# A graph and LSTM layer on one core: the hidden state of each LSTM step is first stored at half scale by one vector instruction, and its two fp16 parts for the matrix product are made from it afterwards

## The chip, the cores and the metric

The kernel runs on one core of a Trainium2 chip. The metric is the device time of one execution in microseconds (us); less is better. Engines are called TensorE (PE in the rows, its weight loads PEld), VectorE (DVE), ScalarE (ACT), GpSimd (POOL) and SyncE (SP). A "q" behind an engine's name (DVEq, PEldq) stands for what its sequencer does by itself: register operations, waits, branches.

## The reference, cut to what matters

6250 nodes with 256 features. A graph layer (gather and sum of 100,000 edges, a two-layer network, batch normalisation) and a linear-attention layer are added to x, and then an LSTM runs over the 6250 nodes as one sequence, with batch 1. Only the LSTM matters here:

```python
x_proj = einsum('btd,gd->btg', x, W_ih) + b_ih + b_hh
def step(carry, xp):
    h, c = carry
    gates = xp + h @ W_hh.T
    i, f, g, o = split(gates, 4, axis=-1)
    c = sigmoid(f) * c + sigmoid(i) * tanh(g)
    h = sigmoid(o) * tanh(c)
    return (h, c), h
```

Behind it, logits of the states choose which states enter a prefix sum and a suffix sum, and the result is added to x.

## The kernel before

The program is a row of stages, each with all engines' instruction streams written by hand and joined by semaphores. A normalisation, the gather and scatter of the edges together with the attention layer, the graph network, the second normalisation, then the LSTM, then the stage that forms the output. The LSTM stage takes most of the span; `steps` writes ten steps per pass of its loop (625 passes, NI), two blocks of B = 5 steps, and every engine has a loop of its own.

The 256 hidden numbers of a state lie on 128 partitions in KD = 2 halves, k = 0 and 1. To keep nearly fp32 accuracy with fp16 products, the weights (`whh`, `wih`) and the state are each held as two fp16 parts: a first part, and the rest that the first leaves. The state is held scaled by 2^14 (H_EXP); RAISE is 2^13, since sigmoid(o) is formed as (1 + tanh(o/2))/2, and so the scaled state is RAISE times (tanh(o/2) + 1) tanh(c).

One LSTM step t goes like this.

- TensorE, `body` in the tensor stream: 12 products with the rest of the weights and the first part of the state (`rest_of_weights`), 12 with the first part of the weights and both parts of the state (`weights`, two columns), both for the gates i, f, g; then 12 for the output gate (`output_gates`). All have a moving operand of one or two columns; each is a weight load and a matmul, and a helper records them all on L1420. The six products of `rest_of_weights(.., 0)` wait for `h1_ready[0]`, the next six for `h1_ready[1]`; `weights(0, 0)`, the 13th product on, waits for `h2_ready[0]`; `weights(0, 1)`, the 16th on, waits for `h2_ready[1]`, and its last product, the 18th, releases VectorE with `ifg_made[0]`; the 24th releases it with `ifg_made[1]`. Behind the 36 products stand those that project the next block's inputs, some 10 a step.
- VectorE, `body` in the vector stream, for k = 0 and then 1 each time: `sum_gates` (L1536), `new_cell` (L1540, a multiply-reduce and the read of its accumulator), `state1` (L1551) and `state2` (L1556).
- ScalarE: the tanh of the three gates of k = 0, of k = 1, of both output gates, and of the cell of k = 0 and of k = 1 (L1498, L1503, L1507).

`state1` is a scan over two elements: from the start value RAISE it forms (o + 1)·RAISE and then that times tanh(c), and writes the fp16 result, the first part, to `hp[.., 3]`. `state2` does the same scan again and subtracts the first part at its second element; the result, the rest, goes to `hp[.., 2]`. `state1(k)` waits for the tanh of the cell (`tc_ready[k]`); `state2(k)` waits for `h1_ready[k]`, which `state1(k)` releases. VectorE's order is state1(0), state1(1), state2(0), state2(1).

In the first step of a block (s == 0) `state1` also waits for the transfer that stores the block's old states (`h_out`). SyncE sends 5 states at a time to U, from elements 2 and 3 of `hp`. The weights are split once, in the gather stage: `split_weights` (L521, L522) has eight units of 512 columns, four of them for `whh`.

Of the kernel before, what the change touches and what calls it, by code (L numbers as in the profile page):

```python
# [26 lines left out]
F16 = mybir.dt.float16  # L27
# [27 lines left out]
NI = NB // 2  # L55
PARTS = 2
H_EXP, X_EXP, W_EXP = 14, 10, 10
RAISE = float(1 << H_EXP - 1)
TINY = 1e-30
LN_EPS = 1e-5  # L60
# [38 lines left out]
def gps_layer_kernel(nc, x, src, dst, gnn_eps, gW1, gb1, gW2, gb2, gamma, beta, w_qkv, b_qkv,  # L99
# [14 lines left out]
    with top, stage, nc.allow_non_contiguous_dma(reason="vectors of 256 numbers, loaded once"):  # L114
        def sem(name):
            return top.enter_context(nc.semaphore(name))
# [156 lines left out]
        with ExitStack() as st:  # L273
# [243 lines left out]
            def split_weights(dve, u):  # L517
                w, k, half = weight_unit(u)
                parts = [(whh, wih)[w][:, p, k, half * 512:(half + 1) * 512] for p in range(PARTS)]
                dve.wait_ge(w_scaled, u + 1)  # L520
                chained(nc.vector.tensor_scalar(parts[0], wT[:, u % 2, :], w_scale[:, w:w + 1], None, ALU.mult))  # L521
                nc.vector.scalar_tensor_tensor(out=parts[1], in0=wT[:, u % 2, :], scalar=w_scale[:, w:w + 1], in1=parts[0],  # L522
                                               op0=ALU.mult, op1=ALU.subtract).then_inc(w_split, 1)
                dve.wait_ge(w_split, u + 1)

            def split_biases(dve):
# [816 lines left out]
        with ExitStack() as st:  # L1343
# [4 lines left out]
            opening = sb("opening", [128, 2], F16, st)  # L1348
# [4 lines left out]
            o_tc = [gates[:, k, 6:8] for k in range(KD)]  # L1353
            o_all = gates[:, :, 6]
# [4 lines left out]
            def pair(name):  # L1359
                return [sem(f"{name}{k}") for k in range(KD)]  # L1360

            lstm0, hp0, tanh0, tanh_loaded = sem("lstm0"), sem("hp0"), sem("tanh0"), sem("tanh_loaded")
# [19 lines left out]
            @block.sync  # L1382
            def _(sp):
                for b in range(2):
                    sp.dma_start(xs_[:, b].rearrange("p c k t -> p (c k t)"), x2_d[:, b * XW:(b + 1) * XW])\
                      .then_inc(xs_in[b], 16)
                with sp.Fori(0, NI, 1) as i:
                    for b in range(2):
                        sp.wait_ge(x_proj, 2 * i + b + 1)
                        sp.sem_inc(sp_turn)  # L1390
                        sp.dma_start(xs_[:, b].rearrange("p c k t -> p (c k t)"),
                                     x2_d[:, bass.ds((2 * i + b + 2) * XW, XW)]).then_inc(xs_in[b], 16)
                        for k in range(KD):
                            sp.wait_ge(h2_ready[k], (2 * i + b + 1) * B)
# [27 lines left out]
            @block.tensor  # L1422
            def _(pe):
                pe.wait_ge(lstm0, 1)
                pe.wait_ge(xs_in[0], 16)
                for m in projection(0):
                    last = matmul(*m)
                last.then_inc(x_proj, 1)
                per_step = -(-(3 * KD * (1 + PARTS * KD) + KD * (1 + 3 * KD)) // B)
                state = {}  # L1430

                def body(t, i, b, s):
                    if s == 0:
# [4 lines left out]
                    def product(to, p, k, g, m, at):  # L1438
                        cols = slice((KD * g + m) * 128, (KD * g + m + 1) * 128)
                        return matmul(to, whh[:, p, k, cols], hp[:, before, k, at], False)  # L1440

                    FIRST, REST, BOTH = slice(3, 4), slice(2, 3), slice(2, 4)

                    def rest_of_weights(m, k):
                        for g in range(3):
                            product(gi[m][b][:, s, g, 0:1], 1, k, g, m, FIRST)

                    def weights(m, k):
                        for g in range(3):
                            last = product(gi[m][b][:, s, g, :], 0, k, g, m, BOTH)  # L1450
                        return last

                    def output_gates():
                        for m in range(KD):
                            to = go[b][:, s, m:m + 1]
                            for k in range(KD):
                                product(to, 1, k, 3, m, FIRST)
                                product(to, 0, k, 3, m, FIRST)
                                last = product(to, 0, k, 3, m, REST)
                        return last  # L1460

                    if due(t):
                        pe.wait_ge(h1_ready[0], t)
                    rest_of_weights(0, 0)
                    rest_of_weights(1, 0)
                    if due(t):
                        pe.wait_ge(h1_ready[1], t)
                    rest_of_weights(0, 1)
                    rest_of_weights(1, 1)
                    if due(t):  # L1470
                        pe.wait_ge(h2_ready[0], t)
                    weights(0, 0)
                    if due(t):
                        pe.wait_ge(h2_ready[1], t)
# [12 lines left out]
                steps(pe, body)  # L1487

            @block.scalar
            def _(act):  # L1490
# [3 lines left out]
                def body(t, i, b, s):  # L1494
# [5 lines left out]

                    def tanh_o():
                        act.wait_ge(o_made_, t + 1)
                        nc.scalar.activation(o_all, go[b][:, s], ACT.Tanh, scale=down).then_inc(o_act, 1)  # L1503

                    def tanh_cell(k):
                        act.wait_ge(c_ready[k], t + 1)
                        nc.scalar.activation(o_tc[k][:, 1:2], gates[:, k, 5:6], ACT.Tanh).then_inc(tc_ready[k], 1)  # L1507

                    tanh_gates(0)
                    tanh_gates(1)  # L1510
# [9 lines left out]
            def _(dve):  # L1520
# [4 lines left out]
                nc.vector.memset(opening[:, 0:1], -RAISE)  # L1525
                nc.vector.memset(opening[:, 1:2], 0.0)
                nc.vector.memset(hp[:], 0.0).then_inc(hp0, 1)
                dve.wait_ge(hp0, 1)
                nc.vector.memset(hp[:, :, :, 1:2], -RAISE).then_inc(lstm0, 1)
                dve.wait_ge(lstm0, 1)  # L1530
                def body(t, i, b, s):
                    at = b * B + s

                    def sum_gates(k):
# [9 lines left out]
                            scale=0.5, scalar=0.0, op0=ALU.mult, op1=ALU.add,  # L1544
                            accum_out=gates[:, k, 5:6]).then_inc(c_ready[k], 1)

                    def state1(k):
                        dve.wait_ge(tc_ready[k], t + 1)
                        if s == 0 and due(16 * i):
                            dve.wait_ge(h_out[b], 16 * i)  # L1550
                        nc.vector.tensor_tensor_scan(hp[:, at, k, 2:4], o_tc[k], opening[:], RAISE, ALU.mult,  # L1551
                                                     ALU.subtract).then_inc(h1_ready[k], 1)

                    def state2(k):
                        dve.wait_ge(h1_ready[k], t + 1)
# [12 lines left out]
                steps(dve, body)  # L1568

# [230 lines left out]
```

## Time and profile before

| | us |
|---|---|
| median of 3 runs | 14175.89 |
| lowest, highest | 14171.85, 14179.95 |
| the profiled execution, its own time | 14171.85 |
| its span | 14170.1 |
| LSTM stage, from about 3010 to 14010 us of the span | about 11000 |

An execution's span runs from its first to its last recorded instruction, and 1.75 us lie around it. Durations in the rows are of this one execution. A matmul is recorded some 165 ns long, since it is pipelined: what counts is how far apart matmuls start. A busy share of an engine therefore does not say that it is the bound.

### The profile page before, as it was taken

The numbers are of one execution on the slowest core, as the hardware profiler recorded it, in microseconds if no ns is written. First come the engines' busy times: TensorE is split into PE (matmuls) and PEld (weight loads), VectorE is DVE, ScalarE is ACT, GpSimd is POOL, SyncE is SP. The second block draws the span as 40 slices with busy tenths as digits, with TensorE's granted clock in tenths as the row PEclk, the third lists the DMA queues.
The fourth block names the chain that finished last, engine by engine and source line by source line (L and its number), as shares of the span: only waits on it lengthen the run. The fifth ranks groups of instructions, "written<-read, shape, count | busy, mean of one in ns | idle before, by whom it ended". The sixth has DMA issues, their size and how long they took to land. (4 is left out here: it accounts for less than half of the span.)

```text
span 14170.1 us, 721250 instructions
## 1 busy us (share of the span) xinstructions
PE 10067.7 (71%) x285273; PEld 9140.3 (65%) x285273; DVE 8619.6 (61%) x65379; ACT 5365.7 (38%) x32393; POOL 2071.4 (15%) x1598
## 2 busy tenths in 40 slices
PE   3444444777777777777777777777777777777776
PEld 2333333667777777777777777777777777777775
DVE  4444222266666666666666666666666666666667
ACT  1111111244444444444444444444444444444443
POOL 5888788300000000000000000000000000000000
PEclk8666777855555555555555555555555555555556
DMA  6555555400000000000000000000000000000001
GB/s 165 89 91 89 81 83 83 94 21 1 1 1 1 1 1 1 1 1 1 1 1 1 1 1 1 1 1 1 1 1 1 1 1 1 1 1 1 1 1 19
DMA packets 2057504, 301.47 MB, mean 21 GB/s; under 512 B 1894943, under 2 KB 2013747, under 8 KB 2056843
## 3 DMA queue, kind: packets, MB, share of 16 engines
q0 software_dynamic: 150048, 204.90, 8.8%
q1 hardware_dynamic: 1896678, 91.09, 8.0%
q10 hardware_dynamic: 10742, 5.06, 0.1%
q8 instruction: 16, 0.26, 0.0%
q14 instruction: 20, 0.16, 0.0%
HBM read 153.07 MB, written 141.27 MB: 21 GB/s over the span
## 5 line engine op out<-in xcount | busy, mean ns | idle before, releaser
L1420 PE MATMUL bank<-hp,whh 128*128 128x1 f16 (+1 forms) x225000 | 7010.9, 166 | 2500.6 <-DVE hp L1551 2500.6
L1420 PEld LDWEIGHTS bank<-hp,whh 128*128 128x128 f16 x225000 | 6499.5, 104 | 3044.1 <-DVE hp L1551 3043.5
L1498 ACT ACTIVATE gates<-bank 128x3 f32<-128x3 f32 x12500 | 2088.7, 174 | 6169.0 <-DVE bank L1536 6169.0
L1536 DVE TENSOR_REDUCE bank<-bank 128x3 f32<-128x6 f32 x12500 | 2077.5, 172 | 2394.7 <-PE bank L1420 2394.7
L1551 DVE TENSOR_TENSOR_SCAN hp<-gates,opening 128x2 f16<-128x2 f32 x12500 | 1979.6, 163 | 741.9 <-ACT gates L1507 125.2
L1420 PE MATMUL bank<-xsteps,wih 128*128 128x10 f16 (+1 forms) x45036 | 2331.0, 170 | 0.0
L1540 DVE CUSTOM_DVE_ANT_1 uv<-gates 128x4 f32<-128x4 f32 x12500 | 2023.4, 163 | 503.3 <-ACT gates L1498 0.2
L1507 ACT ACTIVATE gates<-gates 128x1 f32<-128x1 f32 x12500 | 2269.5, 203 | 0.0
L1420 PEld LDWEIGHTS bank<-xsteps,wih 128*128 128x128 f16 x45036 | 1917.6, 104 | 0.0
L1556 DVE TENSOR_TENSOR_SCAN hp<-gates,hp 128x2 f16<-128x2 f32 x12500 | 1760.9, 161 | 0.0
L1627 POOL TENSOR_TENSOR U<-U (+1 forms) x25 | 27.4, 1135 | 11360.6 <-POOLq L1570 11360.6
L1420 PE MATMUL bank<-ones,gbias 128*128 128x5 bf16 x10008 | 1551.1, 168 | 7.6 <-DMA xsteps<-x_d 7.6
L383 POOL DMA_INDIRECT acc_d<-sums,target x782 | 1268.2, 1622 | 251.3 <-issue 210.0
L405 PE MATMUL bank<-rows,equal 128*128 128x256 f32 x1564 | 691.8, 620 | 783.7 <-DMA rows<-xn_d,staged_i 744.4
L1503 ACT ACTIVATE gates<-bank 128x2 f32<-128x2 f32 x6250 | 1087.5, 174 | 0.0
L405 PEld LDWEIGHTS bank<-rows,equal 128*128 128x128 f32 x1564 | 481.0, 322 | 931.0 <-issue 829.9
L1420 PEld LDWEIGHTS bank<-ones,gbias 128*128 128x128 bf16 x10008 | 1040.8, 104 | 8.0 <-issue 8.0
L1540 DVE DVE_READ_ACCUMULATOR2_ANT gates<- 128x1 f32 x12500 | 1035.5, 83 | 0.0
L416 ACT ACTIVATE sums<-bank 128x512 f32<-128x512 f32 x391 | 212.1, 594 | 1586.4 <-PE bank L405 1586.4
L358 POOL DMA_INDIRECT rows<-xn_d,staged_i x782 | 774.5, 990 | 248.2 <-issue 215.6
L455 DVE TENSOR_TENSOR target<-dstf,move 128x4 int32<-128x4 f32 x196 | 32.1, 164 | 878.3 <-DMA acc_d<-sums,target 873.3
L642 PE MATMUL bank<-kvn 125*128 125x128 f32 x200 | 61.1, 461 | 483.6 <-DVE kvn L748 474.1
(179 smaller groups left out, 3189.9 us busy)
## 6 DMA issues: line engine op xcount, KB each, us to landing
xsteps<-x_d SPq DMA_DIRECT2D x1252, 5.0 KB, 1.8
U<-hp SPq DMA_DIRECT2D x1250, 5.0 KB, 2.5
acc_d<-zero SPq DMA_DIRECT2D x30, 640.0 KB, 15.5
ht<-acc_d SPq DMA_DIRECT2D x75, 224.0 KB
rows<-xn_d,staged_i POOLq DMA_INDIRECT x782
acc_d<-sums,target POOLq DMA_INDIRECT x782, 3.8
xi<-xn_d SPq DMA_DIRECT2D x50, 125.0 KB
xi<-in_x SPq DMA_DIRECT2D x50, 125.0 KB
```

The source lines that it names most:

```text
L358: pool.indirect_dma_start(out=rows[0:P, g, j, :], out_offset=None, in_=xn_d, in_offset=bass.IndirectOffsetOnAxis(ap=staged_i[0:P, g, 0, j: ...
L383: pool.indirect_dma_start(out=acc_d[a], out_offset=bass.IndirectOffsetOnAxis(ap=target[0:P, g, j:j + 1], axis=0), in_=sums[0:P, g, j, :], ...
L405: last = nc.tensor.matmul(prod[j // 2][0:P, j % 2, :], equal[0:P, g, j, 0:P], rows[0:P, g, j, :], start=True, stop=True)
L416: nc.scalar.activation(sums[0:P, g, 2 * m:2 * m + 2, :], prod[m][0:P], ACT.Copy)\
L1420: return nc.tensor.matmul(to, w, v, start=start, stop=True, skip_group_check=True)
L1498: nc.scalar.activation(gates[:, k, 0:6:2], zi[k], ACT.Tanh, scale=down)\
L1503: nc.scalar.activation(o_all, go[b][:, s], ACT.Tanh, scale=down).then_inc(o_act, 1)
L1507: nc.scalar.activation(o_tc[k][:, 1:2], gates[:, k, 5:6], ACT.Tanh).then_inc(tc_ready[k], 1)
L1536: nc.vector.tensor_reduce(zi[k], gi[k][b][:, s], axis=AX.X, op=ALU.add).then_inc(ifg_summed[k], 1)
L1540: nc.vector.tensor_tensor_reduce(out=uv[:, k, :].rearrange("p (a c) -> p a c", a=2), in0=gates[:, k, 0:4].rearrange("p (a c) -> p a c", a= ...
L1551: nc.vector.tensor_tensor_scan(hp[:, at, k, 2:4], o_tc[k], opening[:], RAISE, ALU.mult, ALU.subtract).then_inc(h1_ready[k], 1)
L1556: nc.vector.tensor_tensor_scan(hp[:, at, k, 0:3:2], o_tc[k], hp[:, at, k, 1:4:2], RAISE, ALU.mult, ALU.subtract).then_inc(h2_ready[k], 1)
```

## The change

The state is stored in a new fp16 tile `hu` as (o + 1)·tanh(c), without the factor RAISE, by one instruction on one element (`state`). The products with the rest of the weights read this element; to make up for the missing factor, the rest of `whh` is multiplied by RAISE when the weights are split, by one more instruction in each of the four units of `whh`. Then `parts_of_state` makes the two parts that the first part of the weights needs: a scan, now over three elements (o + 1; that times tanh(c), less the stored element; that times RAISE), and a further instruction on one element that multiplies the stored one by RAISE. `h2_ready[k]` is released by the latter. Semaphore counts start at one instead of being skipped in the first step, so `parts_of_state` waits for the count t + 2 where `state2` waited for t + 1, and TensorE for t + 1 where it waited for t. The number and order of TensorE's products and ScalarE's instructions are unchanged.

```diff
 split_weights:
                 chained(nc.vector.tensor_scalar(parts[0], wT[:, u % 2, :], w_scale[:, w:w + 1], None, ALU.mult))
-                nc.vector.scalar_tensor_tensor(out=parts[1], in0=wT[:, u % 2, :], scalar=w_scale[:, w:w + 1], in1=parts[0],
-                                               op0=ALU.mult, op1=ALU.subtract).then_inc(w_split, 1)
+                rest = wT[:, u % 2, :] if w == 0 else parts[1]
+                last = nc.vector.scalar_tensor_tensor(out=rest, in0=wT[:, u % 2, :], scalar=w_scale[:, w:w + 1],
+                                                      in1=parts[0], op0=ALU.mult, op1=ALU.subtract)
+                if w == 0:
+                    chained(last)
+                    last = nc.vector.tensor_scalar(parts[1], rest, RAISE, None, ALU.mult)
+                last.then_inc(w_split, 1)
 tensor stream:
-                            product(gi[m][b][:, s, g, 0:1], 1, k, g, m, FIRST)
+                            matmul(gi[m][b][:, s, g, 0:1], whh[:, 1, k, cols], hu[:, before, k, HU:HU + 1], False)
...
-                    if due(t):
-                        pe.wait_ge(h1_ready[0], t)
+                    pe.wait_ge(h1_ready[0], t + 1)
                     rest_of_weights(0, 0)
                     rest_of_weights(1, 0)
...
 vector stream:
-                    def state1(k):
+                    def state(k):
                         dve.wait_ge(tc_ready[k], t + 1)
                         if s == 0 and due(16 * i):
                             dve.wait_ge(h_out[b], 16 * i)
-                        nc.vector.tensor_tensor_scan(hp[:, at, k, 2:4], o_tc[k], opening[:], RAISE, ALU.mult,
-                                                     ALU.subtract).then_inc(h1_ready[k], 1)
-
-                    def state2(k):
-                        dve.wait_ge(h1_ready[k], t + 1)
-                        nc.vector.tensor_tensor_scan(hp[:, at, k, 0:3:2], o_tc[k], hp[:, at, k, 1:4:2], RAISE, ALU.mult,
-                                                     ALU.subtract).then_inc(h2_ready[k], 1)
+                        stt(out=hu[:, at, k, HU:HU + 1], in0=gates[:, k, 6:7], scalar=1.0, in1=tc[k], op0=ALU.add,
+                            op1=ALU.mult).then_inc(h1_ready[k], 1)
+
+                    def parts_of_state(k):
+                        dve.wait_ge(h1_ready[k], t + 2)
+                        nc.vector.tensor_tensor_scan(hp[:, at, k, 0:3], gates[:, k, 6:9], hu[:, at, k, 0:3], 1.0,
+                                                     ALU.mult, ALU.subtract)
+                        nc.vector.tensor_scalar(hp[:, at, k, 3:4], hu[:, at, k, HU:HU + 1], RAISE, None, ALU.mult)\
+                          .then_inc(h2_ready[k], 1)
...
-                    state1(0)
-                    state1(1)
-                    state2(0)
-                    state2(1)
+                    state(0)
+                    state(1)
+                    parts_of_state(0)
+                    parts_of_state(1)
```

## Rows read from the trace of the kernel before

**Rows 1.** The page: busy shares, and the span in 40 slices.
```profile
PE 10067.7 (71%) x285273; PEld 9140.3 (65%) x285273; DVE 8619.6 (61%) x65379; ACT 5365.7 (38%) x32393; POOL 2071.4 (15%) x1598
...
PEclk8666777855555555555555555555555555555556
```
**Rows 2.** Waits from 3600 to 13700 us: waiter, releaser, us, times, longest.
```profile
ACT gates L1498 <- DVE bank L1536: 5657.5, 5733, 1.1
PEld bank L1420 <- DVE hp L1551: 2792.6, 5733, 0.6
PE bank L1420 <- DVE hp L1551: 2294.1, 5733, 0.5
DVE bank L1536 <- PE bank L1420: 2193.9, 5733, 0.4
DVE hp L1551 <- ACT gates L1507: 114.8, 573, 0.2
```
**Rows 3.** Timeline of one step, 8011.5 us on: start, length, instructions.
```profile
8011.51 0.32 DVE L1551 TENSOR_TENSOR_SCAN hp<-gates,opening 128x2 f16<-128x2 f32 x2
8011.73 1.04 PEld L1420 LDWEIGHTS bank<-hp,whh 128*128 128x128 f16 x36 [0.47 <-DVE hp L1551]
8011.75 0.28 DVE L1556 TENSOR_TENSOR_SCAN hp<-gates,hp 128x2 f16<-128x2 f32 x2
8012.41 0.33 DVE L1536 TENSOR_REDUCE bank<-bank 128x3 f32<-128x6 f32 x2 [0.38 <-PE bank L1420]
8012.62 0.34 ACT L1498 ACTIVATE gates<-bank 128x3 f32<-128x3 f32 x2 [0.98 <-DVE bank L1536]
8012.83 0.16 DVE L1540 CUSTOM_DVE_ANT_1 uv<-gates 128x4 f32<-128x4 f32 x1
8012.91 0.08 DVE L1540 DVE_READ_ACCUMULATOR2_ANT gates<- 128x1 f32 x1
8013.03 0.36 ACT L1507 ACTIVATE gates<-gates 128x1 f32<-128x1 f32 x2
8013.27 0.16 DVE L1551 TENSOR_TENSOR_SCAN hp<-gates,opening 128x2 f16<-128x2 f32 x1
```
**Rows 4.** Lines by form, same stretch: busy us, mean ns, idle before.
```profile
L1551 DVE TENSOR_TENSOR_SCAN hp<-gates,opening 128x2 f16<-128x2 f32 x11467 | 1816.1, 163 | 680.7 <-ACT gates L1507 114.8
L1556 DVE TENSOR_TENSOR_SCAN hp<-gates,hp 128x2 f16<-128x2 f32 x11466 | 1615.3, 161 | 0.0
```
**Rows 5.** Timeline of the first step of a pass, from 8001 us.
```profile
8001.01 0.26 DVE L1551 TENSOR_TENSOR_SCAN hp<-gates,opening 128x2 f16<-128x2 f32 x2 [0.20 <-ACT gates L1507]
8001.20 0.27 DVE L1556 TENSOR_TENSOR_SCAN hp<-gates,hp 128x2 f16<-128x2 f32 x2
```
**Rows 6.** Small VectorE instructions: ns least/median/most, first and last start.
```profile
L1276 DVE SCALAR_TENSOR_TENSOR nfix<-nsq,nvar x25: 153/154/161, 2870.4 to 2986.4; 125x2 f32<-125x2 f32 x25
L1281 DVE SCALAR_TENSOR_TENSOR nrs<-nfix,nrs x25: 160/160/163, 2870.6 to 2986.6; 125x2 f32<-125x2 f32 x25
L476 DVE TENSOR_SCALAR wtop<-wtop x1: 154/154/154, 142.1 to 142.1; 128x1 f32<-128x1 f32 x1
L1744 DVE TENSOR_TENSOR_SCAN inc<-one,last_inc,wgt x48: 710/728/1423, 14034.5 to 14117.7; 128x250 f32 x46, 128x250 f32<-128x250 f32 x2
```
**Rows 7.** Timeline, pairs of VectorE instructions right behind one another, five places.
```profile
14.54 0.77 DVE L262 BATCH_NORM_AGGREGATE mv<-stats 125x2 f32<-125x6 f32 x10
...
518.23 0.16 DVE L455 TENSOR_TENSOR target<-dstf,move 128x4 int32<-128x4 f32 x1 [7.29 <-DMA acc_d<-sums,target]
518.35 0.42 DVE L575 TENSOR_TENSOR xi<-xi 125x256 f32<-125x256 f32 x1
...
2871.57 0.16 DVE L1261 TENSOR_SCALAR nvar<-bank 125x2 f32<-125x2 f32 x1 [0.85 <-PE bank L1168]
2871.65 0.67 DVE L1247 TENSOR_TENSOR XT<-XT,z 128x500 f32<-128x500 f32 x1
...
2873.88 0.16 DVE L1281 SCALAR_TENSOR_TENSOR nrs<-nfix,nrs 125x2 f32<-125x2 f32 x1
2873.96 0.78 DVE L1295 TENSOR_TENSOR x<-whole,x 128x500 f16<-128x500 f32 x1
...
14016.99 0.16 DVE L1706 TENSOR_SCALAR minus_fw<-fw 128x2 f32<-128x2 f32 x1
14017.06 1.25 DVE L1707 TENSOR_SCALAR wlb<-wl 128x512 f32<-128x512 f32 x1
```
**Rows 8.** Register operations of the sequencers, by their lines, as in rows 6.
```profile
L1535 DVEq ALU_OP  x5616: 40/40/45, 3015.8 to 14005.0; - x194
L574 DVEq FUSED_REGOPS  x39: 46/46/46, 391.4 to 1381.6; - x39
L1463 PEldq ALU_OP  x6240: 32/32/36, 3013.1 to 14003.9; - x195
```
**Rows 9.** The split of the weights in the gather stage, as in rows 6.
```profile
L521 DVE TENSOR_SCALAR whh<-wT,w_scale x4: 486/504/544, 164.8 to 240.0; 128x512 f16<-128x512 f32 x4
```

More of the change, by code:

```diff
@@ L57 @@
 H_EXP, X_EXP, W_EXP = 14, 10, 10
+HU = 1
 RAISE = float(1 << H_EXP - 1)
@@ L1347, in gps_layer_kernel @@
             h_pairs = hp[:].rearrange("p t k c -> p (t k c)").bitcast(F32).rearrange("p (t k c) -> p t k c", k=KD, c=2)
-            opening = sb("opening", [128, 2], F16, st)
+            hu = sb("hu", [128, 2 * B, KD, 4], F16, st)
             gates = sb("gates", [128, KD, 16], F32, st)
@@ L1352, in gps_layer_kernel @@
             zi = [bank[6 + k][:, 0:3] for k in range(KD)]
-            o_tc = [gates[:, k, 6:8] for k in range(KD)]
-            o_all = gates[:, :, 6]
+            tc = [gates[:, k, 7:8] for k in range(KD)]
             gi = [[bank[2 * k + b][:, 0:B * 3 * PARTS].rearrange("p (t g c) -> p t g c", t=B, c=PARTS)
@@ L1360, in pair @@
                 return [sem(f"{name}{k}") for k in range(KD)]
[L1362 removed]
+            lstm0, hu0, tanh0, tanh_loaded = sem("lstm0"), sem("hu0"), sem("tanh0"), sem("tanh_loaded")
             xs_in = [sem(f"xs_in{b}") for b in range(2)]
@@ L1393, in _ @@
                         for k in range(KD):
-                            sp.wait_ge(h2_ready[k], (2 * i + b + 1) * B)
+                            sp.wait_ge(h2_ready[k], (2 * i + b + 1) * B + 1)
                             sp.sem_inc(sp_turn)
@@ L1436, in body @@
                     before = (b * B + s - 1) % (2 * B)
[L1438 to L1442, printed above, removed]
                     def rest_of_weights(m, k):
                         for g in range(3):
-                            product(gi[m][b][:, s, g, 0:1], 1, k, g, m, FIRST)
+                            cols = slice((KD * g + m) * 128, (KD * g + m + 1) * 128)
+                            matmul(gi[m][b][:, s, g, 0:1], whh[:, 1, k, cols], hu[:, before, k, HU:HU + 1], False)
                     def weights(m, k):
                         for g in range(3):
-                            last = product(gi[m][b][:, s, g, :], 0, k, g, m, BOTH)
+                            cols = slice((KD * g + m) * 128, (KD * g + m + 1) * 128)
+                            last = matmul(gi[m][b][:, s, g, :], whh[:, 0, k, cols], hp[:, before, k, 2:4], False)
                         return last
@@ L1454, in output_gates @@
                         for m in range(KD):
-                            to = go[b][:, s, m:m + 1]
+                            cols = slice((KD * 3 + m) * 128, (KD * 3 + m + 1) * 128)
                             for k in range(KD):
-                                product(to, 1, k, 3, m, FIRST)
-                                product(to, 0, k, 3, m, FIRST)
-                                last = product(to, 0, k, 3, m, REST)
-                        return last
-                    if due(t):
-                        pe.wait_ge(h1_ready[0], t)
+                                matmul(go[b][:, s, m:m + 1], whh[:, 1, k, cols], hu[:, before, k, HU:HU + 1], False)
+                                for q in (3, 2):
+                                    last = matmul(go[b][:, s, m:m + 1], whh[:, 0, k, cols],
+                                                  hp[:, before, k, q:q + 1], False)
+                        return last
+                    pe.wait_ge(h1_ready[0], t + 1)
                     rest_of_weights(0, 0)
                     rest_of_weights(1, 0)
-                    if due(t):
-                        pe.wait_ge(h1_ready[1], t)
+                    pe.wait_ge(h1_ready[1], t + 1)
                     rest_of_weights(0, 1)
                     rest_of_weights(1, 1)
-                    if due(t):
-                        pe.wait_ge(h2_ready[0], t)
+                    pe.wait_ge(h2_ready[0], t + 1)
                     weights(0, 0)
-                    if due(t):
-                        pe.wait_ge(h2_ready[1], t)
+                    pe.wait_ge(h2_ready[1], t + 1)
                     weights(0, 1).then_inc(ifg_made[0], 1)
@@ L1502, in tanh_o @@
                         act.wait_ge(o_made_, t + 1)
-                        nc.scalar.activation(o_all, go[b][:, s], ACT.Tanh, scale=down).then_inc(o_act, 1)
+                        nc.scalar.activation(gates[:, :, 6], go[b][:, s], ACT.Tanh, scale=down).then_inc(o_act, 1)
                     def tanh_cell(k):
                         act.wait_ge(c_ready[k], t + 1)
-                        nc.scalar.activation(o_tc[k][:, 1:2], gates[:, k, 5:6], ACT.Tanh).then_inc(tc_ready[k], 1)
+                        nc.scalar.activation(tc[k], gates[:, k, 5:6], ACT.Tanh).then_inc(tc_ready[k], 1)
                     tanh_gates(0)
@@ L1524, in _ @@
                 nc.vector.memset(gates[:, :, 5:6], 0.0)
[L1525 to L1529, printed above, removed]
+                nc.vector.memset(gates[:, :, 8:9], RAISE)
+                nc.vector.memset(hu[:], 0.0).then_inc(hu0, 1)
+                dve.wait_ge(hu0, 1)
+                nc.vector.memset(hu[:, :, :, 0:1], -1.0)
+                nc.vector.memset(hp[:], 0.0).then_inc(lstm0, 1)
                 dve.wait_ge(lstm0, 1)
+                for s_ in (*h1_ready, *h2_ready):
+                    dve.sem_inc(s_, 1)
                 def body(t, i, b, s):
+                    stt = nc.vector.scalar_tensor_tensor
                     at = b * B + s
```

## The prediction

> **What bounds the kernel now.** I read the page first. No engine is full, and from the ninth slice on the picture is the same to the end, with TensorE's granted clock at 0.5, its lower level of 1.2 GHz [rows 1]. A long stage in which all engines idle a little is a chain of latencies, so I took the list of waits. Per step there is one wait of each kind: ScalarE for VectorE's sums, VectorE for TensorE's products, TensorE for L1551, `state1` [rows 2]. It is a ring, passed once per step, 6250 times.
>
> The timeline gives the ring's parts [rows 3]. I put 0 at the start of `state1(0)`, 8011.51; the next one starts at 8013.27, so a step takes some 1755 ns. `state1(0)` takes 163 ns [rows 4], the first weight load starts at 0.21 to 0.22 us (8011.73; I use 215), so 52 ns lie between the end of the VectorE instruction and TensorE's start. The 36 loads span 1.04 us with the last one's own 0.104, so they start (1040 − 104)/35 = 26.7 ns apart without a gap: the waits for `h1_ready[1]`, `h2_ready[0]` and `h2_ready[1]` cost nothing at present. The 13th product starts at 215 + 12 × 26.7 = 535, the 16th at 215 + 15 × 26.7 = 615.
>
> How much room have they? `state1(1)` starts at 160 (two of them span 0.32), when its tanh arrives. `state2(0)` starts at 240 (8011.75) and, with 157 to 165 ns and 52 ns of notice, is ready for TensorE at about 450 against 535. `state2(1)`, the end of the 0.28 pair, starts near 360 and ends at 525: ready at 577, against 615. So the second part of k = 1 is only 38 ns from being the bound. VectorE idles 0.38 us after it until the sums [rows 3]; more work there would be free, but not if it stands ahead of the release that TensorE waits for.
>
> **The change, part by part.**
>
> `state(k)`. The scan of 163 ns becomes a scalar_tensor_tensor with an immediate on one element. The nearest rows are the same kind on two elements, 154 and 160 ns [rows 6]. I take 155: `h1_ready[0]` comes 8 ns sooner and TensorE starts at 207. If nothing else were late, the 13th product would be at 527 and the 16th at 607, and the step 8 ns shorter. `state(1)` still waits for its tanh and starts at 160, ending at 315.
>
> `parts_of_state(k)`. Two instructions per k where there was one, and the release comes at the end of the second. VectorE overlaps small instructions, so what counts is how far apart they start and how long the last one takes. An instruction with a satisfied wait starts 80 ns behind the one before: `state2(0)` behind `state1(1)` (160 to 240), and 0.08 us in two other pairs [rows 3, 7]; I take 78. One without a wait follows in 0.07 us (L1706, L1707) [rows 7]; I take 69, and 3 more behind the scan, whose third element costs (728 − 163)/248 = 2.3 ns [rows 4, 6]. The multiplication on one element takes 154 ns [rows 6].
>
> Register operation. `state2` waited for t + 1, a value that VectorE's sequencer had made for the sums, once a step, 40 ns each, in the idle time ahead of them [rows 8]. `parts_of_state` needs t + 2, and nothing before it in the step does. So a register operation stands between `state(1)` and the first scan. A pair with such an operation (46 ns) between its two instructions starts 0.12 us apart, against 0.08 without [rows 7, 8]. With one of 40 ns, issued at once because `state(1)` was itself held by a wait, I take 100. TensorE's own value, made once a step now, is made once a step afterwards [rows 8]; that costs nothing, under cover of the queue of loads.
>
> The chain on VectorE is then: state(1) 160; scan(0) 260; multiplication(0) 332, done at 486, at TensorE 538, 11 late for the 13th product; scan(1) 332 + 78 = 410; multiplication(1) 482, done 636, at TensorE 688. The 16th product starts at 688 instead of 615: **73 ns more per step**. The early start of TensorE is lost in this wait. Behind the 16th product everything follows as before: 18th and 24th product, sums, tanh, cell, both chains of k shift alike; the output gate's products and the projections stand behind it too and still end before TensorE's next start. VectorE's last start, 482, is far from its next sums at about 970.
>
> First step of a pass. There `state1(0)` is late by some register work and a wait, and `state1(1)` starts only 100 behind it [rows 5]. `state2(0)` at 190 is bound by its own `state1(0)`: 163 + 34. Afterwards: scan(0) at the later of 155 + 34 and 100 + 100, so 200; multiplication 272, scan 350, multiplication 422, done 576, at TensorE 628, 13 over 615. Mean over ten steps: (9 × 73 + 13)/10 = 67 ns, times 6250 = 419 us.
>
> Splitting the weights. Four more instructions of 512 columns, near 504 ns, with the chain's own wait [rows 9]: 2 us, and more likely hidden, as VectorE is a third busy in the gather stage. I count 2; it decides nothing.
>
> Sum against the profiled execution's own time: 14171.85 + 419 + 2 = 14593 us. The median of the runs is 4 us above that execution, less than the rounding of the gaps; I say 14590.
>
> **Bounds of the disputed gaps.** Lowest: ten instructions in a row span 0.77 with the last one's 0.15 [rows 7], 69 ns apart on average; I let all four gaps be 65 and the register operation nothing: 160 + 260 + 154 + 52 = 626, 11 over 615. In the first step of a pass, 189 + 195 + 154 + 52 = 590 is under 607, so 8 are won. Mean 9 ns, 57 us: 14230. Highest: 120 for the gap with the register operation, 88 for the others as between L1540 and its accumulator read (8012.83 to 8012.91, rounded up) [rows 3, 7], and 160 for the multiplication: 160 + 120 + 3 × 88 + 160 + 52 = 756, 141 over; in the first step 81. Mean 135, 844 us: 15020.
>
> VectorE: DVE Perf Modes, of the Trainium skill, says in "The DRAIN you can't avoid" that the next operation does not start until the pipe has emptied. The trace disagrees for these sizes: `state2(0)` starts 80 ns after `state1(1)`, which takes 163. The rival below works out what it would cost.
>
> **Rivals.**
>
> The register operation costs nothing (the sequencer makes t + 2 elsewhere, or it hides in the gap). For it: the operation of 40 ns is short of the 78 that lie between two instructions anyway. Against: the pair at 518.23. Then scan(0) 238, multiplication 310, scan 388, multiplication 460, done 614, at TensorE 666: 51 more; first step 189, 261, 339, 411, done 565, at 617: 2 more. Mean 46, 288 us: 14460.
>
> Faster: VectorE starts these one-element instructions closer together, so that `h2_ready[1]` comes before TensorE is there, and only the shorter `state` shows. It decides where the four gaps average (607 − 52 − 154 − 160)/4 = 60 ns or less. Then 8 ns × 6250 = 50 us come off: 14125. For it: the elements are fewer than in any row. Against: the closest row is 69 on average, and element counts hardly move these durations (154 for one element, 154 to 160 for two).
>
> Trace analysis ("Optimizing Scalar/DVE Operations"), of the Trainium skill, puts the overhead at about 60 ns per VectorE instruction on SBUF and advises breaking up instructions that cause bubbles elsewhere, which speaks for this rival; by that figure the sum would be 160 + 240 + 154 + 52 = 606, just in time, an estimate of 14125 us. The nearest gaps in this trace are 69 to 80 ns.
>
> No overlap: every instruction waits for the end of the one before. Then scan(0) 315, multiplication 480, scan 634, multiplication 799, done 953, at TensorE 1005: 390 more, 2440 us, 16600. Only if two instructions without a wait between them behave otherwise than L1706 and L1707.
>
> The costs above mine (gaps of 80 to 88, register operation 120): 14680 to 15020.
>
> **How the numbers follow.** My forecast with its own spread, 14490 to 14680: 0.46. Register operation free, 14350 to 14490: 0.26. Costs above: 0.13. Between no change and 14350, the gaps near their lowest: 0.04. Faster: 0.07. Within 0.2% (28 us, about what a measurement of this kernel can tell from no change): 0.03. No overlap: 0.01. A range from 14350 to 14780 takes in the first two and half of the third, 0.79. Slower is the sum of the others, 0.90.
>
> **What the changed profile would show.** A step of some 1830 ns. `state` at 153 to 160 ns and TensorE's first load some 8 ns sooner after it. The scan behind `state(1)` by about 100 ns, with a register operation of VectorE's sequencer in between; the others 70 to 80 apart. A gap in TensorE's loads between the 15th and 16th product of some 70 ns, put down to the multiplication. If that gap is missing, the forecast is wrong, and the gaps on VectorE say why; if it sits ahead of the 13th, the scan or the register operation costs more than I think.

## The result and the profile after

The changed kernel takes 14492.36 us (median of 4 runs, 14484.85 to 14494.75), the kernel before 14173.87 (4 runs, 14168.59 to 14179.95): ratio 1.0224, 95% interval 1.0206 to 1.0242. It is slower by some 318 us. Its span is 14493.2 us, 323 more than before.

The page of the changed kernel: busy shares of the engines, then the granted clock of TensorE in 40 slices, to be read against [rows 1]. VectorE has 12,504 instructions more; the clock is at its lower level through the whole LSTM stage, as before.
```profile
PE 10393.9 (72%) x285273; PEld 9462.8 (65%) x285273; DVE 9237.9 (64%) x77883; ACT 5363.4 (37%) x32393; POOL 2065.5 (14%) x1598
...
PEclk8666767855555555555555555555555555555556
```
The waits of the changed kernel from 3600 to 13700 us, against [rows 2]. It is the same ring. The counts say how long a step takes: 5571 steps in 10100 us are 1813 ns each, where 5733 were 1762. The difference, 51.5 ns when the starts of `state(0)` are averaged over all steps, times 6250 is 322 us: the whole loss is in the LSTM's step.
```profile
ACT gates L1496 <- DVE bank L1538: 5786.3, 5571, 1.1
PEld bank L1425 <- DVE hu L1553: 2717.3, 5570, 0.6
PE bank L1425 <- DVE hu L1553: 2232.7, 5570, 0.5
DVE bank L1538 <- PE bank L1425: 1869.5, 5571, 0.3
```
One step of the changed kernel, VectorE and then TensorE's weight loads, against [rows 3]. L1553 is `state`, L1558 the scan, L1560 the multiplication.
```profile
8012.47 0.32 DVE L1553 SCALAR_TENSOR_TENSOR hu<-gates 128x1 f16<-128x1 f32 x2
8012.73 0.17 DVE L1558 TENSOR_TENSOR_SCAN hp<-gates,hu 128x3 f16<-128x3 f32 x1
8012.81 0.15 DVE L1560 TENSOR_SCALAR hp<-hu 128x1 f16<-128x1 f16 x1
8012.87 0.16 DVE L1558 TENSOR_TENSOR_SCAN hp<-gates,hu 128x3 f16<-128x3 f32 x1
8012.94 0.15 DVE L1560 TENSOR_SCALAR hp<-hu 128x1 f16<-128x1 f16 x1
8013.42 0.33 DVE L1538 TENSOR_REDUCE bank<-bank 128x3 f32<-128x6 f32 x2 [0.34 <-PE bank L1425]
```
```profile
8012.69 0.40 PEld L1425 LDWEIGHTS bank<-hu,whh 128*128 128x128 f16 x12 [0.47 <-DVE hu L1553]
8013.01 0.45 PEld L1425 LDWEIGHTS bank<-hp,whh 128*128 128x128 f16 x12
```
Here the loss can be seen. Twelve loads without a gap span 11 × 26.7 + 104 = 398 ns: the 0.40 of the first row. The next twelve, the 13th to 24th product, span 0.45: TensorE stood still for some 50 ns among them. This shows as no idle time, because a load is recorded 104 ns long and each overlaps the next; one has to compare spans of equal counts. The multiplication of k = 1 starts at 8012.94, ends at 8013.09, and the 16th product cannot start before some 8013.14.

Averaged over the ordinary steps in the trace, with 0 at the start of `state(0)` or `state1(0)`:

| ns | before | predicted | after |
|---|---|---|---|
| `state(1)`, `state1(1)` starts | 160 | 160 | 160 |
| scan(0), `state2(0)` starts | 239 | 260 | 257 |
| multiplication(0) starts | | 332 | 338 |
| scan(1), `state2(1)` starts | 357 | 410 | 400 |
| multiplication(1) starts | | 482 | 470 |
| the last of them ends | 522 | 636 | 618 |
| first product starts | 215 | 207 | 217 |
| 13th product starts | 538 | 538 | 540 |
| 16th product starts | 618 | 688 | 673 |

VectorE's instructions of the changed kernel over the same stretch as in [rows 4], and the new register operation, against [rows 8]:
```profile
L1553 DVE SCALAR_TENSOR_TENSOR hu<-gates 128x1 f16<-128x1 f32 x11140 | 1767.2, 163 | 662.8 <-ACT gates L1505 112.4
L1558 DVE TENSOR_TENSOR_SCAN hp<-gates,hu 128x3 f16<-128x3 f32 x11140 | 1664.4, 161 | 0.0
L1560 DVE TENSOR_SCALAR hp<-hu 128x1 f16<-128x1 f16 x11140 | 1559.8, 148 | 0.0
```
```profile
L1557 DVEq ALU_OP  x5570: 40/40/45, 3601.2 to 13698.7; - x199
```
`state` takes 163 ns, as long as the scan that it replaced. So the change brings TensorE's start forward by nothing.

### The profile page after: what moved, and what is told of

Its sections match the earlier page's. It is cut to its first block and busy times, and to the rows that moved or that the text cites. A ratio compares the mean times of both kernels' runs of the same rounds, so it can differ in the third digit from the quotient of the medians.

```text
span 14493.2 us, 734382 instructions
## 1 busy us (share of the span) xinstructions
PE 10393.9 (72%) x285273; PEld 9462.8 (65%) x285273; DVE 9237.9 (64%) x77883; ACT 5363.4 (37%) x32393; POOL 2065.5 (14%) x1598
## 5 line engine op out<-in xcount | busy, mean ns | idle before, releaser
L1425 PE MATMUL bank<-hu,whh 128*128 128x1 f16 x100000 | 5540.0, 166 | 2504.9 <-DVE hu L1553 2504.9
L1425 PEld LDWEIGHTS bank<-hu,whh 128*128 128x128 f16 x100000 | 4647.4, 105 | 3048.5 <-DVE hu L1553 3048.0
L1425 PE MATMUL bank<-hp,whh 128*128 128x2 f16 (+1 forms) x125000 | 5183.8, 166 | 0.0
L1425 PEld LDWEIGHTS bank<-hp,whh 128*128 128x128 f16 x125000 | 4799.4, 105 | 0.0
L1553 DVE SCALAR_TENSOR_TENSOR hu<-gates 128x1 f16<-128x1 f32 x12500 | 1982.9, 163 | 743.6 <-ACT gates L1505 125.9
L1558 DVE TENSOR_TENSOR_SCAN hp<-gates,hu 128x3 f16<-128x3 f32 x12500 | 1867.5, 161 | 0.0
L1560 DVE TENSOR_SCALAR hp<-hu 128x1 f16<-128x1 f16 x12500 | 1750.2, 148 | 0.0
L1631 POOL TENSOR_TENSOR U<-U (+1 forms) x25 | 26.7, 1104 | 11684.3 <-POOLq L1574 11684.3
```

Source lines behind the costliest of these rows:

```text
L1425: return nc.tensor.matmul(to, w, v, start=start, stop=True, skip_group_check=True)
L1553: stt(out=hu[:, at, k, HU:HU + 1], in0=gates[:, k, 6:7], scalar=1.0, in1=tc[k], op0=ALU.add, op1=ALU.mult).then_inc(h1_ready[k], 1)
L1558: nc.vector.tensor_tensor_scan(hp[:, at, k, 0:3], gates[:, k, 6:9], hu[:, at, k, 0:3], 1.0, ALU.mult, ALU.subtract)
L1560: nc.vector.tensor_scalar(hp[:, at, k, 3:4], hu[:, at, k, HU:HU + 1], RAISE, None, ALU.mult)\
```

## The experiments

Each experiment was timed beside the kernel before on the same chip. They are called e1, e2 and so on; ahead of each result stands what was expected of it.

**The register operation (e1).** The changed kernel with the counts of the kernel before:
```diff
-                    pe.wait_ge(h1_ready[0], t + 1)
+                    if due(t):
+                        pe.wait_ge(h1_ready[0], t)
...
-                for s_ in (*h1_ready, *h2_ready):
-                    dve.sem_inc(s_, 1)
...
-                        dve.wait_ge(h1_ready[k], t + 2)
+                        dve.wait_ge(h1_ready[k], t + 1)
```


> The changed kernel with the semaphore counts of the kernel before: nothing is counted up in advance, parts_of_state waits for t + 1, which VectorE's sequencer already has, so no register operation stands behind state(1). In the changed kernel's trace the first scan starts 97 ns behind state(1), the 16th product at 673 after the start of state(0), 55 later than in the kernel before. Theory (the register operation is part of the chain to the 16th product): the scan follows in 79 ns as state2(0) did, the 16th product starts at about 655, and every step gets 18 ns shorter (27 in the first of a pass): 117 us less, 14375. Rival (the 97 ns are the new instruction kinds' own gap, the register operation hides in it): no change, 14490.

Measured: 14346.4 us, ratio 1.0121 (1.0104 to 1.0137), 146 less than the changed kernel where 117 were expected. A step of this kernel:
```profile
8011.51 0.33 DVE L1554 SCALAR_TENSOR_TENSOR hu<-gates 128x1 f16<-128x1 f32 x2
8011.75 0.16 DVE L1559 TENSOR_TENSOR_SCAN hp<-gates,hu 128x3 f16<-128x3 f32 x1
8011.82 0.15 DVE L1561 TENSOR_SCALAR hp<-hu 128x1 f16<-128x1 f16 x1
8011.88 0.15 DVE L1559 TENSOR_TENSOR_SCAN hp<-gates,hu 128x3 f16<-128x3 f32 x1
8011.95 0.15 DVE L1561 TENSOR_SCALAR hp<-hu 128x1 f16<-128x1 f16 x1
```
The first scan follows `state(1)` in 77 ns on average instead of 97, the 16th product starts at 644 instead of 673. The first scan itself also takes 159 instead of 167 ns and the multiplication follows sooner, which is where the further 9 ns come from. The register operation carries 24 ns of the 51.5 per step (1813.1 to 1788.9): nearly half. In the ordinary steps it is 29 of 55 ns, more than half. The mean is lower in part because in e1 the first sum of a pass comes late, 963 ns after `state(0)` against 926 in the other steps; why it does, no run shows.

**The same counts in the kernel before (e8)**, as the other way round: `state2` waits for t + 2, TensorE for t + 1, everything else unchanged.
```diff
-                        dve.wait_ge(h1_ready[k], t + 1)
+                        dve.wait_ge(h1_ready[k], t + 2)
```


> The kernel before with only the semaphore counts of the change: counted up by one in advance, state2 waits for t + 2, TensorE for t + 1. A register operation then stands between state1(1) and state2(0). Theory (it cost 18 to 24 ns per step in the changed kernel only because the chain to the 16th product had no room left): state2(0) starts at 257 instead of 239 and is at TensorE at 470, before 538; state2(1) stays at 357; no gap, no change: 14174 us. Rival (a register operation in the step costs its 20 ns anywhere): 14174 + 120 = 14295.

Measured: 14171.77 us, ratio 1.000 (0.9991 to 1.0009). `state2(0)` starts at 256 instead of 239, and the 36 loads are as close as before (1.03 us; the 16th product starts at 618):
```profile
8010.17 0.32 DVE L1550 TENSOR_TENSOR_SCAN hp<-gates,opening 128x2 f16<-128x2 f32 x2
8010.43 0.26 DVE L1555 TENSOR_TENSOR_SCAN hp<-gates,hp 128x2 f16<-128x2 f32 x2
```
```profile
8010.39 1.03 PEld L1420 LDWEIGHTS bank<-hp,whh 128*128 128x128 f16 x36 [0.47 <-DVE hp L1550]
```
The two starts are 0.26 us apart against 0.24 in [rows 3]. One operation costs 146 us in the one kernel and nothing in the other.

**How much room was there (e3, e4)?** One and two idle multiplications in the kernel before, ahead of `state2(1)`:
```diff
                     state2(0)
+                    nc.vector.tensor_scalar(idle[:, 0, at:at + 1], opening[:, 0:1], RAISE / (1 << 12), None, ALU.mult)
+                    nc.vector.tensor_scalar(idle[:, 1, at:at + 1], opening[:, 0:1], RAISE / (1 << 12), None, ALU.mult)
                     state2(1)
```


> The kernel before with one more one-element multiplication on VectorE, whose result nobody reads, between state2(0) and state2(1). Theory (state2(1) has 38 to 45 ns of room ahead of the 16th product, and the gap before it holds an instruction for nothing): state2(1) starts at about 375 instead of 357, is at TensorE at 592, before 618: no change, 14174 us. Rival (every further VectorE instruction costs its 65 to 78 ns): 14174 + 6250 x 0.07 = 14610.

> The kernel before with two such idle multiplications between state2(0) and state2(1). Theory: state2(1) starts at about 440, done at 605, at TensorE 657 to 662: 40 to 44 ns more in the nine ordinary steps of a pass, nothing in the first, 240 us: 14410. So the cost starts only with the second instruction. Rival (each instruction costs 65 to 78 ns): 14174 + 6250 x 0.14 = 15050. Rival (VectorE's release isn't what holds TensorE): no change, 14174.

Measured: with one 14177.13 us, ratio 1.000 (0.999 to 1.001); with two 14298.54, ratio 1.0085 (1.0068 to 1.0101). With two, one step:
```profile
8011.03 0.32 DVE L1552 TENSOR_TENSOR_SCAN hp<-gates,opening 128x2 f16<-128x2 f32 x2
8011.26 0.16 DVE L1557 TENSOR_TENSOR_SCAN hp<-gates,hp 128x2 f16<-128x2 f32 x1
8011.34 0.15 DVE L1567 TENSOR_SCALAR idle<-opening 128x1 f16<-128x1 f16 x1
8011.40 0.15 DVE L1568 TENSOR_SCALAR idle<-opening 128x1 f16<-128x1 f16 x1
8011.46 0.15 DVE L1557 TENSOR_TENSOR_SCAN hp<-gates,hp 128x2 f16<-128x2 f32 x1
```
```profile
8011.24 1.07 PEld L1421 LDWEIGHTS bank<-hp,whh 128*128 128x128 f16 x36 [0.47 <-DVE hp L1552]
```
The 36 loads span 1.07 against 1.04 in [rows 3]. The threshold is where theory had it: the first instruction costs nothing, the second does. Its price, 119 us against the kernel before timed beside it, is half of the 240 expected. `state2(1)` starts at 432, not 440, and when it starts right behind another instruction it takes 155 ns, not 165: it ends at 587 and the 16th product starts at 640, 22 late. The room was 618 − (522 + 52) = 44 ns.

**The multiplication on another engine (e2, e5).** In the changed kernel ScalarE multiplies, VectorE's multiplication is left out and its scan releases `h2_ready[k]`; TensorE waits for both engines.
```diff
+                        act.wait_ge(h1_ready[k], t + 2)
+                        nc.scalar.activation(hp[:, b * B + s, k, 3:4], hu[:, b * B + s, k, HU:HU + 1], ACT.Copy, scale=RAISE)\
+                          .then_inc(hs_ready[k], 1)
...
                     pe.wait_ge(h2_ready[1], t + 1)
+                    pe.wait_ge(hs_ready[1], t + 1)
```


> The changed kernel with the one-element multiplication of parts_of_state moved to ScalarE, which is idle then; TensorE waits for both engines. Theory (the loss is the two VectorE instructions per k in a row ahead of the 16th product): state(1) ends at 323, scan(1) starts at 357 and is done at 522, ScalarE starts its second multiplication at 357, takes 174 to 203 and is done at 560 at the latest, at TensorE 612, just ahead of 618. The gap ahead of the 16th product is gone, and with it the whole loss: 14176 us, within 0.2% of the kernel before. Rival 1 (the loss is in TensorE's reading of two tiles, or the waits): stays at 14490. Rival 2 (ScalarE's path is slower than 203 + 34): the gap shrinks only in part, 14200 to 14400.

Measured: 14559.05 us, ratio 1.027 (1.0253 to 1.0287), slower than the changed kernel. VectorE's scan(1) starts at 357, as expected, ScalarE's second instruction starts at 356, takes 206 ns and ends at 562, and still the 16th product starts at 675. ScalarE's two instructions and TensorE's loads in one step, and then its sequencer at the line of the added wait for k = 1 (ns least/median/most, first and last start):
```profile
8013.16 0.37 ACT L1518 ACTIVATE hp<-hu 128x1 f16<-128x1 f16 x2
8013.18 0.40 PEld L1427 LDWEIGHTS bank<-hu,whh 128*128 128x128 f16 x12 [0.47 <-DVE hu L1561]
8013.51 0.46 PEld L1427 LDWEIGHTS bank<-hp,whh 128*128 128x128 f16 x12
```
```profile
L1476 PEldq EVENT_SEMAPHORE  x6250: 51/51/51, 2996.0 to 14389.0; - x196
```
Of the two waits ahead of the product one shows as a wait instruction of the sequencer, recorded 51 ns long. By its line it is the wait for ScalarE, the one that comes last, and the next load starts 77 ns after the start of this instruction. The same with both engines counting up one semaphore, so that TensorE waits once:
```diff
-                          .then_inc(hs_ready[k], 1)
+                          .then_inc(h2_ready[k], 1)
...
-                    pe.wait_ge(h2_ready[1], t + 1)
-                    pe.wait_ge(hs_ready[1], t + 1)
+                    pe.wait_ge(h2_ready[1], 2 * t + 2)
```


> As e2, but ScalarE and VectorE count up the same semaphore per k, and TensorE waits once for it at 2t + 2. In e2 the second multiplication ended on ScalarE 564 ns after the start of state(0), the extra wait of TensorE's sequencer was recorded 33 ns later, and the 16th product started only at 676. Theory (ScalarE is in time, the second wait instruction costs some 77 ns): the 16th product starts at 564 + 54 = 618, where it starts in the kernel before; the gap ahead of it is gone: 14180 us, within 0.2% of the kernel before, 310 less than the changed kernel. Rival (the wait instruction costs nothing, ScalarE's result reaches TensorE later than its end): stays near e2, 14560.

Measured: 14183.44 us, ratio 1.0008 (0.9999 to 1.0017). The products 13 to 24 span 0.40 again:
```profile
8011.16 0.40 PEld L1425 LDWEIGHTS bank<-hu,whh 128*128 128x128 f16 x12 [0.47 <-DVE hu L1557]
8011.48 0.40 PEld L1425 LDWEIGHTS bank<-hp,whh 128*128 128x128 f16 x12
```
The 16th product starts at 620. ScalarE was in time, then, and e2 lost its time with the extra wait instructions. This also settles the cause. `hu`, the three-element scan, the scaled weights and even the register operation are all still there, and the loss is gone; what went is the pair of multiplications ahead of the release. It also says that the change has nothing to win: without the loss it is the kernel before, not faster.

**The duration of `state` (e9).** The kernel before with two idle instructions behind `state2(1)`, each held by a wait:
```diff
                     state2(1)
+                    dve.wait_ge(h2_ready[1], t + 1)
+                    stt(out=idle32[:, 0:1], in0=gates[:, 1, 6:7], scalar=1.0, in1=gates[:, 1, 7:8], op0=ALU.add, op1=ALU.mult)\
+                      .then_inc(idled, 1)
+                    dve.wait_ge(idled, 2 * t + 1)
+                    nc.vector.tensor_scalar(idle16[:, 0:1], opening[:, 0:1], 2.0, None, ALU.mult).then_inc(idled, 1)
```


> The kernel before with two idle instructions behind state2(1), in VectorE's idle time, each held by a wait: the form of state (one element, immediate scalar) but written in fp32, and a one-element multiplication in fp16. It measures the term in which state was put at 155 ns and showed 163. Theory (the 8 ns come from the fp16 result): 155 for the fp32 form, 163 for the fp16 multiplication. Rival (163 belongs to this pair of inputs or to an instruction that a wait has held): 163 for the fp32 form. The time stays at 14174 us, as both lie in the 0.38 us in which VectorE waits for TensorE.

Measured, in one execution: the fp32 form of `state` 159 ns, the fp16 multiplication 156 (medians of 6250). Neither theory's numbers: the fp16 result accounts for 4 of the 8 ns at most, the rest stays open. The time was 14377.41 us, against an expected 14174. In the nine ordinary steps nothing changed (1751 ns), but once per pass VectorE came late by some 340 ns:
```profile
8002.49 0.32 DVE L1554 TENSOR_TENSOR_SCAN hp<-gates,opening 128x2 f16<-128x2 f32 x2
8002.74 0.28 DVE L1559 TENSOR_TENSOR_SCAN hp<-gates,hp 128x2 f16<-128x2 f32 x2
8003.05 0.16 DVE L1572 SCALAR_TENSOR_TENSOR idle<-gates 128x1 f32<-128x1 f32 x1
8003.24 0.16 DVE L1575 TENSOR_SCALAR idle<-opening 128x1 f16<-128x1 f16 x1
8003.73 0.24 DVE L1539 TENSOR_REDUCE bank<-bank 128x3 f32<-128x6 f32 x2 [0.33 <-PE bank L1423]
```
The sums come 1.24 us after `state1(0)` instead of 0.90 [rows 3]. The row names TensorE as releaser, but its products had long been there: 0.49 us pass between the start of VectorE's last instruction and its first sum. In them lie the branch and the register operations that turn its loop. In the kernel before, whose last VectorE instruction of a pass starts at 358, this turn lies under TensorE's products. 625 × 0.34 = 210 us, the 205 that were lost.

**The step that begins a pass (e6, e7, e10, e11).** In the kernel before, the steps of [rows 5] are 93 ns longer than the others, since the wait for the store and the register operation for its value stand ahead of `state1(0)`. That is the same kind of cost as the change's, and it was there already. It is not the waits alone that cost: the first step of the second block has the same ones and no register operation, and the step that leads to it takes 1754 ns like the others. At the start of a pass the register operation starts only when ScalarE's tanh has ended (37 ns after it, in one such step), and `state1(0)` 89 ns after that. The sequencer's rows at that line, one register operation and three wait instructions per pass:
```profile
L1550 DVEq EVENT_SEMAPHORE  x1872: 21/21/21, 3015.5 to 13999.4; - x188
L1550 DVEq ALU_OP  x624: 45/45/45, 3015.4 to 13990.6; - x156
```
First the wait is moved ahead of the sums:
```diff
-                        if s == 0 and due(16 * i):
-                            dve.wait_ge(h_out[b], 16 * i)
...
+                    if s == 0 and due(16 * i):
+                        dve.wait_ge(h_out[b], 16 * i)
                     sum_gates(0)
```


> The kernel before with the wait for the store of the old states (h_out), and the register operation that makes its value, moved ahead of the sums of the first step of each block, where VectorE idles. In the kernel before the step ahead of the first state1 of a pass takes 1845 ns, the others 1752. Theory (a register operation and waits in the chain cost their full time, also here): the 93 ns per pass go, 625 x 0.093 = 58 us, 14116 us, ratio 0.996. Rival (it is the turn of TensorE's or ScalarE's loop that makes this step long): no change, 14174.

Measured: 14129.76 us, ratio 0.9971 (0.996 to 0.9982), 43 us won of 58. The register operation now lengthens the turn of the loop, and the first sum of a pass comes at 930 instead of 900, 30 ns late.

> e5 with the wait for the store moved as in e6. Theory: both losses are separate, e5 less 58 us: 14120. If e5 leaves a gap ahead of the 16th product, more is left by that gap times 6250. Rival (the late state(0) in the first step hides part of the chain, so that the gain is less there): 14140 to 14180.

Measured: 14180.42 us, ratio 1.0007 (0.9998 to 1.0016), no gain over e5. At the second block of a pass, `sum_gates(0)` got two waits, and the one for TensorE's products, the later one, was put in the wait instruction: the sum starts 64 ns after the start of that instruction, at 969 instead of 900. What the first block won, the second lost. In e6 the same two waits stand ahead of this sum, and yet no wait instruction is recorded there and the sum isn't late; in that kernel a register operation stands ahead of the sums in every step (L1535, ALU_OP), which the changed kernel has behind `state(1)` instead. That it takes one of the two waits is likely, but not shown. Then, in the kernel before, the store's wait behind the sums:

> As e6, but the wait for the store and its register operation stand behind the two sums, where VectorE waits 0.25 us for ScalarE, and not ahead of them. In e6 the turn of VectorE's loop and the two register operations in a row took longer than TensorE's products, so that the first sum of a pass came 30 ns late. Theory: behind the sums nothing is late, all 92 ns per pass go, 58 us: 14116, ratio 0.996 or a little less. Rival (the turn of another engine's loop is what remains): as e6, 14130.

Measured: 14230.95 us, ratio 1.0052 (1.0038 to 1.0066), slower. The first step of a block, and then an ordinary one:
```profile
8004.02 0.33 DVE L1536 TENSOR_REDUCE bank<-bank 128x3 f32<-128x6 f32 x2 [0.38 <-PE bank L1420]
8004.54 0.16 DVE L1540 CUSTOM_DVE_ANT_1 uv<-gates 128x4 f32<-128x4 f32 x1 [0.18 <-ACT gates L1498]
...
8005.88 0.33 DVE L1536 TENSOR_REDUCE bank<-bank 128x3 f32<-128x6 f32 x2 [0.42 <-PE bank L1420]
8006.29 0.16 DVE L1540 CUSTOM_DVE_ANT_1 uv<-gates 128x4 f32<-128x4 f32 x1
```
0.52 us from the sums to the cell instead of 0.41, for the same reason, now in both blocks: ScalarE's result is what the cell waits for last, and by its line (L1539) the wait instruction holds the wait for it. Last, the store's wait is given an instruction of its own:
```diff
                     sum_gates(1)
+                    if s == 0 and due(16 * i):
+                        dve.wait_ge(h_out[b], 16 * i)
+                        dve.sem_inc(dve_turn)
```


> As e10, but the wait for the store is carried by an instruction of its own (a count on a semaphore that nobody reads), so that new_cell(0) carries only the wait for ScalarE's result. In e10 new_cell(0) had two waits; the one that comes last, ScalarE's, stood in a wait instruction ahead of it (875), and new_cell(0) started 99 ns after that, in the first step of both blocks: 14231 us. Theory (a second wait instruction costs its 64 to 99 ns only when the wait that decides stands in it): the 99 ns go in both blocks, and with them the 92 ns of the kernel before: 14162 less 58, 14105 to 14116. Rival (any wait instruction between the sums and new_cell costs its time): 14200 or more.

Measured: 14109.18 us (5 runs, 14097.33 to 14119.82), ratio 0.9958 (0.9945 to 0.9972). It is faster than both kernels: 54 us less than the kernel before timed beside it. The waits of this kernel from 3600 to 13700 us, 5766 steps, 1752 ns each:
```profile
PEld bank L1421 <- DVE hp L1550: 2756.1, 5766, 0.5
```

## Why the prediction was right, and where it was off

**The ring and the wait that decides.** Borne out. All clearances were as read, the release of `h2_ready[1]` became late, and e3, e4 and e5 show it from three sides. TensorE's products, ScalarE and the clock are as before.

**`state` at 155 ns.** Wrong by 8: it is 163, the same as the scan. The nearest rows had been of another stage, on 125 partitions and in fp32 [rows 6]. The size does not matter for the forecast, since the early start was lost anyway, but the rival "faster" rested on it. With 163 ns it would have come to no gain at all.

**The chain on VectorE.** The predicted 73 ns at the 16th product were 55. The register operation was sized right (100 predicted, 97 measured, and e1 shows that it is the cause). The mis-sized term is the third gap, multiplication(0) to scan(1): put at 78, measured 62. The last multiplication took 148 ns where 154 were put. Against them stands the first gap behind a scan, 81 where 72 were put. The other terms cancel but for 2 ns. The start before was 618 rather than 615, from rows rounded to 10 ns. So the mechanism was right, and the step that was off is the size of these gaps.

**The first step of a pass.** 13 ns predicted, 25 measured (638 against 613): the register operation follows `state(1)` there later than elsewhere, and the scan starts at 224, not 200.

**Per step and in sum.** 67 ns predicted, 51.5 measured; 419 us against 322. The 55 ns of an ordinary step arrive in full (1807 against 1753); the first step of a pass loses 24, and so the mean is 51.5. The forecast of 14590 lies 98 us above the measured time, which is just inside its own spread of 14490 to 14680, and the rival without a cost of the register operation, 14460, lies nearer in time though its mechanism is refuted by e1: the smaller gaps made up for it. Of 4 more instructions in the split, of 444 ns each, at most 1.6 us show in the start of the LSTM stage; 2 were put.

**The two rules cited.** VectorE: DVE Perf Modes ("The DRAIN you can't avoid"), of the Trainium skill, says that the next operation does not start until the pipe has emptied, and adds what the prediction left out: "A next op that is not held starts earlier". The trace agrees with this second sentence: in the changed kernel scan(1) starts 62 ns after the start of a multiplication of 147. The rival without overlap did not come about. Perfetto Trace Analysis ("Optimizing Scalar/DVE Operations"), of the Trainium skill, has about 60 ns per VectorE instruction on SBUF, from which the prediction made an estimate of no loss. The figure is met within 2 ns in one gap of the chain, while the others are 71, 81 and, with the register operation, 97, and they average 78. Its advice to break up instructions did not help here: the first product does not start sooner, as `state` is no shorter than the scan.

## What to carry to other kernels

In a ring of latencies, an instruction costs nothing up to the room of the release behind it and its time beyond; so work out that room (44 ns here, of a step of 1753) before adding anything ahead of a release, and count register operations and waits with it. Move what need not stand in the ring out of it, to an idle engine or an idle moment, and look at the turn of the loop separately, since its idle moment is shorter. Where one instruction has to wait for two things, see which wait ends up in a separate wait instruction: if it is the one that comes last, one shared count, or an instruction of its own for the other wait, takes the cost away.

## What the runs showed of the hardware beyond that

- Where the wait that decides stands in a wait instruction of its own, the instruction behind it starts 77 ns after the start of the wait instruction on TensorE (e2), 64 ns on VectorE ahead of a sum (e7) and 99 ns ahead of the multiply-reduce (e10). What is lost against the same wait on the instruction itself is 55 ns at the 16th product (675 against 620 in e5), 69 at the sum (969 against 900) and some 100 in e10 (steps of 1850 to 1856 ns against 1750).
- The gap between small VectorE instructions depends on the pair: 60 to 62 ns multiplication to scan, 71 to 74 scan to multiplication where the scan had started close behind another instruction, 81 where a wait or a register operation had held it, 77 to 79 behind `state` or a two-element scan. A scan that starts close behind another instruction takes 154 to 159 ns, one that was held 163 to 167.
- The turn of VectorE's loop can be what the next pass waits for: in e9 0.49 us lie between the start of the last instruction of a pass and the first of the next, though TensorE's products were long there, and the timeline shows this as idle time with TensorE as the releaser. In the changed kernel the same stretch is 0.48 us, as in its other steps, and nothing is late.
